# Last attention stage: the key bias as a 33rd row of the score products

### Which function is being tuned?

```python
k_mem, v_mem = jnp.split(memory, 2, axis=2)
Q = _split_heads(query, NUM_HEADS) * dh ** (-0.5)      # query: layer norm of x
Kh = _split_heads(k_mem, NUM_HEADS)
Vh = _split_heads(v_mem, NUM_HEADS)
logits = jnp.einsum('bhqd,bhkd->bhqk', Q, Kh) + b      # b: one number for each key
valid = (jnp.arange(S)[None, :] < seq_len[:, 0:1]).astype(jnp.float32)
logits = logits + MASK_VALUE * (1.0 - valid)[:, None, None, :]   # -1e12
weights = jax.nn.softmax(logits, axis=-1)
out = jnp.einsum('bhqk,bhkd->bhqd', weights, Vh)
```

### Which lines change?

The bias becomes a 33rd contraction row of the score products. The 32 channels of a head group lie at partitions 0 and 64, so that row 32 and row 96 are free for the bias; the two halves of the channels (h) stand side by side in the free dimension. The query gets a column of ones in that place, and is turned by two transposes in place of one. The masked keys are made in two GpSimd instructions of 128x512 in place of one. The key load is four transfers for each sequence (two of channels, two of the bias row). The bias products, the three-part split at the program's start and its 12 transfers in the layer before go. The softmax scale moves from the query copy into the head mask. New constants are set at the start of the stage, and the key buffer is cleared before the first load.

```diff
-                link(nc.vector.tensor_tensor(sum32[:, :], kb32[:, :], rest32[:, :], ALU.add))
-                link(nc.vector.tensor_copy(K.part32[:, 0, :], sum32[:, :]))
-                link(nc.vector.tensor_tensor(rest32[:, :], sum32[:, :], K.part32[:, 0, :], ALU.subtract))
...
+                link(nc.vector.tensor_tensor(K.bias32[:, :], kb32[:, :], rest32[:, :], ALU.add))
...
-                for r in range(4):
-                    for i in range(3):
-                        row = 32 * r + i
-                        sp.dma_start(K.kbias_rows[row:row + 1, :].rearrange("o (b k) -> o b k", b=NB), K.part32[:, i, :])\
-                            .then_inc(K.kbias_moved, 16)
...
+                sp.wait_ge(rows_cleared, 1)
                 for b in range(NB):
                     need(sp, scores_ready, 2 * (b - 3))
-                    sp.dma_start(kT[:, b % 4, :], A["ctxT"].rearrange("b (c p) t -> p b c t", p=P)[:, b, 0, :])\
-                        .then_inc(keys_loaded[b % 4], 16)
+                    for e in range(2):
+                        sp.dma_start(kT[64 * e:64 * e + 32, b % 4, :, :], channels[0, e, :, b, :, :]).then_inc(keys_loaded[b % 4], 16)
+                        sp.dma_start(kT[64 * e + 32:64 * e + 33, b % 4, :, :], bc(K.bias32[b:b + 1, :].unsqueeze(1), [1, 2, P]))\
+                            .then_inc(keys_loaded[b % 4], 16)
...
-                    nc.tensor.transpose(K.O[:, 1, 0:P], xn[:, b % 2, :], ident[:, :]).then_inc(xn_turned, 1)
+                    for h in range(2):
+                        m = nc.tensor.transpose(K.O[:, 1, h * P:(h + 1) * P], xn[:, b % 2, 2 * h:2 * h + 2, :], ident[:, :])
+                    m.then_inc(xn_turned, 1)
...
-                    for r in (2 * h, 2 * h + 1):
-                        own = slice(32 * r, 32 * r + 32)
-                        nc.tensor.matmul(bank[:, r % 2, :], qT[own, b % 2, :], kz[own, b % 2, :, :], start=True, stop=False)
-                    for r in (2 * h, 2 * h + 1):
-                        own = slice(32 * r, 32 * r + 3)
-                        bias = bc(K.kbias_rows[own, b * P:(b + 1) * P].unsqueeze(1), [3, 4, P])
-                        m = nc.tensor.matmul(bank[:, r % 2, :], K.ones_bf[own, :], bias, start=False, stop=True)
+                    for e in range(2):
+                        own = slice(64 * e, 64 * e + 33)
+                        m = nc.tensor.matmul(bank[:, e, :], qT[own, b % 2, h, :], kz[own, b % 2, h, :, :], start=True, stop=True)
                     m.then_inc(scores_ready, 1)
...
+                nc.vector.memset(kT[:, :, :, :], 0.0).then_inc(rows_cleared, 1)
+                ln_statistics(nc, K, v, ln_chain)
+                nc.vector.memset(xn[:, :, :, 32:64], 0.0).then_inc(constants_set, 1)
...
-                    nc.scalar.mul(qT[:, b % 2, :], K.O[:, 1, 0:P], float(HD) ** -0.5).then_inc(query_ready, 1)
+                    nc.scalar.copy(qT[:, b % 2, :, :], K.O[:, 1, 0:2 * P].rearrange("p (h t) -> p h t", h=2)).then_inc(query_ready, 1)
...
-                    nc.gpsimd.tensor_tensor(kz[:, b % 2, :, :], bc(kT[:, b % 4, :].unsqueeze(1), [P, 4, P]),
-                                            bc(head4[:, :].unsqueeze(2), [P, 4, P]), ALU.mult).then_inc(keys_ready, 1)
+                    for h in range(2):
+                        m = nc.gpsimd.tensor_tensor(kz[:, b % 2, h, :, :], bc(kT[:, b % 4, h, :].unsqueeze(1), [P, 4, P]),
+                                                    bc(head4[:, :].unsqueeze(2), [P, 4, P]), ALU.mult)
+                    m.then_inc(keys_ready, 1)
```

More of the change, by code:

```diff
@@ L61, in setup_block @@
         kb32 = sb("kb32", [NB, P])
-        sum32 = sb("sum32", [NB, P])
         rest32 = sb("rest32", [NB, P])
@@ L118, in _ @@
                 link(nc.vector.tensor_scalar(rest32[:, :], iota32[:, :], len32[:, 0:1], -1e12, ALU.is_ge, ALU.mult))
-                link(nc.vector.tensor_tensor(sum32[:, :], kb32[:, :], rest32[:, :], ALU.add))
-                link(nc.vector.tensor_copy(K.part32[:, 0, :], sum32[:, :]))
-                link(nc.vector.tensor_tensor(rest32[:, :], sum32[:, :], K.part32[:, 0, :], ALU.subtract))
-                link(nc.vector.tensor_copy(K.part32[:, 1, :], rest32[:, :]))
-                link(nc.vector.tensor_tensor(sum32[:, :], rest32[:, :], K.part32[:, 1, :], ALU.subtract))
-                link(nc.vector.tensor_copy(K.part32[:, 2, :], sum32[:, :]))
+                link(nc.vector.tensor_tensor(K.bias32[:, :], kb32[:, :], rest32[:, :], ALU.add))
                 v.wait_ge(lens_loaded, 48)
@@ L2743, in sem @@
             return c.enter_context(nc.semaphore(f"l3_{name}"))
-        kT = sb("kT", [P, 4, P])
-        kz = sb("kz", [P, 2, 4, P])
+        kT = sb("kT", [P, 4, 2, P])
+        kz = sb("kz", [P, 2, 2, 4, P])
         head4 = sb("head4", [P, 4])
         vx = sb("vx", [P, 2, H, C])
-        xn = sb("xn", [P, 2, D])
-        qT = sb("qT", [P, 2, P])
+        xn = sb("xn", [P, 2, 4, 64])
+        qT = sb("qT", [P, 2, 2, P])
         top = sb("top", [P, 2, 8])
@@ L2759, in layer3_attention @@
         keys_loaded = [sem(f"keys_loaded{k}") for k in range(4)]
+        rows_cleared = sem("rows_cleared")
         constants_set = sem("constants_set")
+        heads_scaled = sem("heads_scaled")
         keys_ready = sem("keys_ready")
@@ L2785, in _ @@
             def _(sp):
+                channels = A["ctxT"].rearrange("b (c h e i) t -> c e i b h t", h=2, e=2, i=32)
+                sp.wait_ge(rows_cleared, 1)
                 for b in range(NB):
                     need(sp, scores_ready, 2 * (b - 3))
-                    sp.dma_start(kT[:, b % 4, :], A["ctxT"].rearrange("b (c p) t -> p b c t", p=P)[:, b, 0, :])\
-                        .then_inc(keys_loaded[b % 4], 16)
+                    for e in range(2):
+                        sp.dma_start(kT[64 * e:64 * e + 32, b % 4, :, :], channels[0, e, :, b, :, :]).then_inc(keys_loaded[b % 4], 16)
+                        sp.dma_start(kT[64 * e + 32:64 * e + 33, b % 4, :, :], bc(K.bias32[b:b + 1, :].unsqueeze(1), [1, 2, P]))\
+                            .then_inc(keys_loaded[b % 4], 16)
             @block.tensor
             def _(pe):
-                pe.wait_ge(K.kbias_moved, 16 * 12)
+                pe.wait_ge(heads_scaled, 4)
                 ident = K.w["ident"]
@@ L2871, in _ @@
                     .then_inc(constants_set, 1)
-                ln_statistics(nc, K, v, ln_chain)
+                v.wait_ge(constants_set, 4)
+                nc.vector.memset(xn[:, :, :, 32:33], 1.0).then_inc(heads_scaled, 1)
+                nc.vector.tensor_scalar(head4[:, :], head4[:, :], float(HD) ** -0.5, None, ALU.mult).then_inc(heads_scaled, 1)
+                v.wait_ge(heads_scaled, 2)
+                for e in range(2):
+                    nc.vector.memset(head4[64 * e + 32:64 * e + 33, :], 1.0).then_inc(heads_scaled, 1)
                 def grid_of(u):
@@ L2958, in _ @@
             def _(pool):
-                pool.wait_ge(constants_set, 3)
                 def rstd(t):
@@ L2967, in normalise @@
                     need(pool, xn_turned, b - 1)
-                    nc.gpsimd.tensor_scalar(xn[:, b % 2, :], K.x[:, b, :], K.mean[:, b:b + 1], K.rstd[:, b:b + 1],
+                    nc.gpsimd.tensor_scalar(xn[:, b % 2, :, 0:32], K.x[:, b, :].rearrange("p (g i) -> p g i", g=4), K.mean[:, b:b + 1], K.rstd[:, b:b + 1],
                                             ALU.subtract, ALU.mult).then_inc(xn_ready, 1)
                 def keys(b):
-                    pool.wait_ge(keys_loaded[b % 4], 16 * (b // 4) + 16)
+                    pool.wait_ge(keys_loaded[b % 4], 64 * (b // 4) + 64)
                     need(pool, scores_ready, 2 * (b - 1))
-                    nc.gpsimd.tensor_tensor(kz[:, b % 2, :, :], bc(kT[:, b % 4, :].unsqueeze(1), [P, 4, P]),
-                                            bc(head4[:, :].unsqueeze(2), [P, 4, P]), ALU.mult).then_inc(keys_ready, 1)
+                    for h in range(2):
+                        m = nc.gpsimd.tensor_tensor(kz[:, b % 2, h, :, :], bc(kT[:, b % 4, h, :].unsqueeze(1), [P, 4, P]),
+                                                    bc(head4[:, :].unsqueeze(2), [P, 4, P]), ALU.mult)
+                    m.then_inc(keys_ready, 1)
                 def gated_values(b):
@@ L2988, in _ @@
                 normalise(0)
+                pool.wait_ge(constants_set, 4)
+                pool.wait_ge(heads_scaled, 4)
                 keys(0)
@@ L3242, in program @@
         K.ones_row, K.ones_bf, K.ones_f = sb("ones_row", [1, P]), sb("ones_bf", [P, P], BF16), sb("ones_f", [P, P])
-        K.neg32, K.part32 = sb("neg32", [NB, P], BF16), sb("part32", [NB, 3, P], BF16)
+        K.neg32, K.bias32 = sb("neg32", [NB, P], BF16), sb("bias32", [NB, P])
         K.S, K.T, K.O, K.J = ps("S"), ps("T"), ps("O"), ps("J")
@@ L3267, in program @@
         clear_semaphores(nc)
-        K.kbias_rows, K.kbias_moved = sb("kbias_rows", [P, NB * P], BF16), sem("kbias_moved")
         layer2_ffn(nc, K, A)
```

### Where does the old version spend its time?

One profiled execution on the slowest core, in us unless ns is written; L12 is line 12 of the kernel. 1 busy time (PEld: TensorE's weight loads), 2 busy tenths in 40 slices (PEclk: granted clock), 3 DMA queues, 4 the chain that ended last, 5 costly groups with the idle time before them and its releaser, 6 DMA issues. The chain is left out here.

```text
span 1476.0 us, 28939 instructions
## 1 busy us (share of the span) xinstructions
PE 1337.9 (91%) x11131; PEld 997.4 (68%) x11139; DVE 1083.3 (73%) x2357; ACT 702.0 (48%) x1099; POOL 572.1 (39%) x594
## 2 busy tenths in 40 slices
PE   2999979999899789999999999999947499999898
PEld 1677757777666478888888888888736256566565
DVE  5788857777788668888888888886656468888622
ACT  0666634445433134444444444444416257777544
POOL 2444437443333423344444445444410054444321
PEclk9999979999999899999999999999978679999989
DMA  6342205331223200001000011100000000000001
GB/s 184 94 142 82 73 1 173 116 116 59 59 60 84 77 4 22 23 23 36 26 23 23 23 37 36 45 19 4 1 11 2 6 12 12 11 13 12 1 22 36
DMA packets 58840, 66.52 MB, mean 45 GB/s; under 512 B 8474, under 2 KB 46084, under 8 KB 58452
## 3 DMA queue, kind: packets, MB, share of 16 engines
q1 hardware_dynamic: 57440, 64.18, 14.5%
q10 hardware_dynamic: 1268, 0.53, 0.1%
HBM read 62.09 MB, written 2.49 MB: 44 GB/s over the span
## 5 line engine op out<-in xcount | busy, mean ns | idle before, releaser
L2190 POOL TENSOR_TENSOR l_exp<-l_exp,l_rec 128x1024 f32<-128x1024 f32 x64 | 121.5, 1898 | 318.0 <-DVE l_rec L2005 318.0
L1864 PE MATMUL J<-l_ctxT,w_wkv 128*128 128x128 f32 x1024 | 124.6, 281 | 8.2 <-DMA l_ctxT<-in_ctxT 8.2
L1864 PEld LDWEIGHTS J<-l_ctxT,w_wkv 128*128 128x128 f32 x1024 | 118.5, 194 | 12.1 <-issue 8.3
L1877 PE MATMUL J<-w_wkv,l_ctxT 128*128 128x512 f32 x256 | 120.9, 595 | 0.0
L2003 DVE TENSOR_REDUCE l_rec<-l_exp 128x8 f32<-128x1032 f32 x64 | 78.6, 1228 | 47.6 <-ACT l_exp L2133 47.6
L1989 DVE TENSOR_REDUCE l_top<-S 128x8 f32<-128x1024 f32 x64 | 78.0, 1220 | 30.3 <-PE S L1904 30.0
L2128 ACT COPY l_qT<-J 128x512 f32<-128x512 f32 x64 | 37.5, 586 | 114.1 <-PE J L1892 114.1
L2119 ACT ACTIVATE l_kT<-J,l_neg_nullk 128x512 f32<-128x512 f32 x64 | 43.6, 680 | 90.9 <-PE J L1864 90.9
L2931 ACT ACTIVATE l_exp<-l_exp 128x1024 f32<-128x1024 f32 x64 | 67.7, 1058 | 30.9 <-DVE l_exp L2886 30.9
L2133 ACT ACTIVATE l_exp<-l_exp 128x1032 f32<-128x1032 f32 x64 | 68.2, 1065 | 20.6 <-DVE l_exp L1995 19.3
L1995 DVE TENSOR_TENSOR l_exp<-S,l_top 128x1024 f32<-128x1024 f32 x64 | 77.9, 1218 | 0.0
(11 more groups left out here) (459 smaller groups left out, 3403.9 us busy)
## 6 DMA issues: line engine op xcount, KB each, us to landing
m_spread<-m_kept SPq DMA_DIRECT2D x32, 512.0 KB, 5.7
l_ctxT<-in_ctxT SPq DMA_DIRECT2D x64, 128.0 KB, 3.0
m_spread<-m_kept SPq DMA_DIRECT2D x32, 256.0 KB, 4.8
l_fold_w<-in_up_w SPq DMA_DIRECT2D x9, 512.0 KB, 4.0
l_fold_w<-in_down_w SPq DMA_DIRECT2D x9, 512.0 KB, 3.8
ctx<-in_ctx SPq DMA_DIRECT2D x8, 512.0 KB, 5.2
x<-in_x SPq DMA_DIRECT2D x4, 512.0 KB, 7.5
l_mask_bc<-in_mask_BxS_fk SPq DMA_DIRECT2D x4, 512.0 KB, 6.3
```

The lines of the kernel that those rows point to most:

```text
L1864: m = nc.tensor.matmul(K.J[:, i, t * P:(t + 1) * P], K.w["wkv2"][:, j, f:f + P], ctxT[:, b % 4, j, :], start=(j == 0), stop=(j == 1))
L1877: m = nc.tensor.matmul(K.J[:, 0, :], ctxT[:, b % 4, j, :], K.w["wkv2"][:, j, f:f + 512], start=(j == 0), stop=(j == 1))
L2190: nc.gpsimd.tensor_tensor(exp[:, s, :, 0:P], exp[:, s, :, 0:P], bc(rec[:, s, :].unsqueeze(2), [P, NT, P]), ALU.mult)\
```

### What were the times without the change?

| Stretch, us | TensorE | VectorE | ScalarE | GpSimd | granted clock |
|---|---|---|---|---|---|
| 1186 to 1200 (14 us) | 14.00 | 9.72 | 7.78 | 5.06 | 0.55 |
| 1240 to 1280 (40 us) | 40.00 | 34.84 | 30.38 | 20.45 | 1.00 |
| 1320 to 1360 (40 us) | 40.00 | 34.30 | 30.99 | 19.90 | 1.00 |

### Faster or slower?

The kernel now needs 0.79% less time.

The changed kernel takes 1468.57 us (median of 4 runs, 1467.67 to 1468.72) against 1480.19 us for the kernel before, measured beside it (4 runs, 1477.84 to 1482.35): 11.6 us less, a ratio of 0.9921 with a 95% interval of 0.9903 to 0.9938. The forecast was 14.1 us less.

The account below looks back on a forecast made before the run. TensorE was taken to bound the last attention: 6.29 - 0.64 + 0.15 = 5.80 us a sequence, 32 x 0.49 = 15.7 us saved, about 1.5 lost at the start, under 1 perhaps gained; net about 14, so 1466.5 us, range 1462 to 1473.

Parts of the forecast that it names:

- Direction and limit: Last attention, steady part: TensorE sets the pace and narrowly stays the limit, 5.80 us a sequence against VectorE's 5.47; faster 0.92.
- The bias pair: Last attention, each unit: two bias products hold TensorE 0.32 us, so dropping them saves 0.64 us a sequence.
- The rival reading: Score products, from the experiments: 33-row products in 64-row halves lose 0.1 us a unit; no chance given.
- The second transpose: Query turn on TensorE: one added transpose gives back 0.13 to 0.17 us a sequence, 0.15 in the sum.
- Products in 64-row halves: Score products, last attention: two 33-row halves work side by side as two 32-row ones do, no loss expected.
- strongest way to end slower: Score products: 33-row products not overlapping in pairs, about 0.85 us more a unit, about 1520 us; slower overall 0.05.
- The start of the stage: Start of the last attention: clearing before first load and a second key copy of 1.04 us lose about 1.5 us.
- The shorter split at the program's start: Program's start: the shorter split may give under 1 us of gain.

### Why was the prediction right, and which term was too large?

**The main cause.** The change takes 11.6 us off (1480.19 to 1468.57 us) because TensorE alone sets the pace of the last attention, and two bias products in each unit no longer stand in its program. With the bias products left out of the kernel before, and nothing else changed, a sequence went from 6.29 to 5.85 us and the program was 12 to 14 us shorter (12.3 by the ratio on record, 14.1 by the medians). The changed kernel keeps 0.33 us of that 0.44 us for each of 32 sequences, since its second query transpose takes 0.11 us back: with one transpose in place of two a sequence took 5.86 us instead of 5.97 us.

**Direction and limit: right.** The prediction read from VectorE's two idle waits, both ended by TensorE, that TensorE was the limit, and that it would narrowly stay so at 5.8 us. It did. With the query copied twice, 0.37 us more of ScalarE work for each sequence, the round grew by only 0.01 to 0.02 us. With half of the key copies taken from GpSimd it stayed at 5.96 us. With one query transpose in place of two, about 0.10 us less on TensorE, it was 0.11 us shorter, so that work came back in full. VectorE still waits 0.65 us for TensorE in 5.97 us.

**The bias pair: mis-sized, 0.32 us predicted, 0.22 us measured.** This is the step that made the forecast of 14 us too large. The prediction took the distance from the start of the bias products to the start of the values as their price. That distance holds 0.22 us of streaming, the time in which the 512 columns pass (about one column in each cycle of 2.4 GHz, an estimate from these numbers), and a gap of 0.10 us before the values, whose 128-row weights begin to load only then. With the bias products gone the same gap stands behind the score products, which run in two passes: the values start 0.53 us after the second pass, where the bias products started 0.43 us after it. For 64 units that is 64 x 0.10 = 6.4 us of the predicted gain that could not come. The rival reading, that products of 33 rows run slower than products of 32, is excluded: the kernel before without its bias products, at 32 rows, has the same 1.06 us from score products to values as the changed kernel at 33.

The Trainium skill bears on the gap: its page "TensorEngine Tiling (Array Packing)", section "Key Properties", says that changing the tiling mode drains TensorE. The traces agree as far as they go: from the second pass of the score products it is 0.43 us to the bias products, which use parts of the array's rows as the score products do, and 0.53 us to the values, which use all rows; the first pass of the score products, behind work on all rows, also takes 0.53 us. That the gap is a drain, and not the weight load by itself, was not tried separately.

**The second transpose: a little over-sized.** 0.15 us was put down as its cost and 0.11 us measured; over 32 sequences this made the forecast gain 1.3 us too small. The round was predicted as 5.80 us and is 5.97 us; at the gain of a steady round 32 sequences give 10.3 us (32 x 0.323) instead of 15.7 us.

**Products in 64-row halves: right.** 33-row products run side by side in pairs as 32-row ones did; in both kernels the second pass starts 0.53 us after the first. The prediction's strongest way to end slower, about 1520 us if the products did not overlap in pairs, did not come about.

**The start of the stage: right.** About 1.5 us of loss was put down, and 1.40 us came: 0.38 us of waiting for the bias row's transfer, and 1.0 us for the second key copy. With one key copy the 1.0 us was gone. The prediction put the wait down to the clearing of the key buffer alone; the trace shows that the first load was issued 1.17 us later for it, but also that four transfers in place of one put the last of them 1.52 us behind the first. Which of the two would have cost how much alone was not tried.

**The shorter split at the program's start: not visible in the end.** Under 1 us of gain was put down. The changed kernel had a lead of 1.04 us in the program's first 24 us, but the last attention began at 1179.2 us, against 1178.6 us before. The two kernels with the same program ahead of this stage, the one before and the one with only its bias products left out, began it at 1178.6 and 1176.0 us, so executions differ there by more than the lead. Where it went is open.

**What the profile pair flatters, and where the total was lucky.** The stage shrank by 11.1 us between the two profiles (217.9 to 206.8 us, first to last VectorE instruction). That is 1.4 us more at the start, 9.4 us less in 29 steady rounds, 0.3 us less at the end, and 2.8 us less in the first two rounds, which run at half clock at first. Those two took 15.1 us before and 12.3 us after; in the three variants of the changed kernel (one query transpose, the query copied twice, one key copy) they took 13.7 to 14.0 us. About 1.5 us of the 2.8 us is therefore when the clock rose in this one execution, not the change. By the prediction's sum the 29 steady rounds should have given 14.2 us, 4.8 us more than they did, and the first two 1.0 us, 1.8 us less than they did; so it is in part luck that the total missed by only 2.5 us. The 14.1 us that the kernel before gained without its bias products are partly luck too: they equal 32 x 0.44 us, yet in its profile the stage was only 12.0 us shorter (the clock rose so late that its third round still took 8.01 us) and began 2.6 us earlier, which the edit does not explain. This size of variation is also why the steady rounds, which agree within 0.03 us in each trace but for one or two, were the better measure than the medians for steps of 0.1 us.

TensorE's busy time would have told nothing: it is 40.00 of 40 us in a steady stretch before and after, while a sequence went from 6.29 to 5.97 us. The Trainium skill says so too: "Trainium Kernel Development and Optimization", section "Performance Expectations", calls matmul busy time a bad metric of the distance to the limit, since matmuls are pipelined.

### What carries over to other kernels?

When a small matmul is to be given up, price it by the time in which its columns pass, not by the distance to the next instruction: the gap ahead of a change of tile shape may stay behind whichever product comes last, as 0.10 of 0.32 us did here. Fold a bias into a spare contraction row when TensorE sets the pace, and charge against it what it moves to others: a second transpose (0.11 us a sequence on the same engine), and a doubled key copy that cost 1.0 us once and nothing after, since GpSimd was busy only half of the time before. To see which engine sets the pace, take or add work on one engine and compare the distance between two equal instructions in the steady part, since a wait named in the trace need not be the one that counts.

### What did the hardware show beyond that?

The idle time of a weight load was put down to ScalarE's copy of the turned exponentials (0.76 us, 18.2 us in all between 1210 and 1350 us), yet that copy ran from 1292.89 for 1.01 us and had ended 0.51 us before the load began at 1294.41. It was the last release that the trace could name, not what the load waited for: the load began 0.52 us after the second pass of the score products (1293.89) and 1.05 us after the first, and in the kernel before without its bias products likewise 1.05 us after the first. No run delayed that copy itself; the second copy of the query delayed the sequence's other one.

The clock rose from 1.2 to 2.4 GHz 15 us after the first score product before and 10 us after it in the changed kernel, after work of the same kind; in the changed kernel's three variants it was 13.5 to 14.7 us, and in the kernel before without its bias products 18.5 us. The first two rounds took 1.5 to 1.7 us longer in those variants than in the changed kernel, where a steady round differed by at most 0.11 us, so a gain of that size at a stage's start should not be read from one profile.
